# Rare-row search and gather moved into two existing stages, marking columns in a matrix of their own

### What is the reference?

```python
edge_index = jnp.stack([src, dst])
x = x + _L0_gnn_ref(_layernorm(x, axis=-1), edge_index, ...)
...
def _gnn_layer(x, row, col, W, b, g, beta):          # _L0_gnn: twice
    agg = jax.ops.segment_sum(x[col], row, num_segments=n)
    deg = jnp.maximum(jax.ops.segment_sum(ones, row, n), 1.0)[:, None]
    h = (x + agg / deg) @ W.T + b
    hn = (h - mean(h)) * rsqrt(var(h) + EPS) * g + beta
    return silu(hn)
...
def _gcn_conv(x, W, b, s, d, norm, n):               # _L1_gnn: three times
    h = x @ W
    return jax.ops.segment_sum(h[s] * norm[:, None], d, num_segments=n) + b
```

### What does the change do?

The search runs inside `rank_tables`, between the first memset and the running sum of the degrees on DVE; the gather for `by_dst` is issued there by POOL, and its masking stands at the end of DVE's program of that block. The gather for `by_src` is issued at the start of `sage_linear` with l = 1, its masking stands between the tenth and the eleventh of DVE's 25 tiles, and its store behind the load of x on SP. The marks go to DRAM once, as a matrix `m.marks` of 128 rows of 625 floats; every pass loads them by DMAs of their own, one behind each of the five loads of its first chunk, which are now 125 wide. The row pitch of `by_src` falls from 3150 to 3125 floats. `rare_rows` and the two blocks of `rare_rest` are gone.

```diff
-    m.by_src = nc.dram_tensor("by_src", (NBLK, P, NODES + RARE), F32, kind="Internal").ap()
+    m.by_src = nc.dram_tensor("by_src", (NBLK, P, NODES), F32, kind="Internal").ap()
+    m.marks = nc.dram_tensor("marks", (P, NBLK * RARE), F32, kind="Internal").ap()
...
     rank_tables(nc, m, r)
-    rare_rows(nc, m)
-    rare_rest(nc, m, m.by_dst, 0)
...
-    rare_rest(nc, m, m.by_src, 1)
     residual(nc, m, XN)
...
@@ rank_tables
             def _(sp):
                 sp.wait_ge(lifted, 1)
                 sp.dma_start(m.lows..., r.lows...).then_inc(sent, 16)
+                sp.wait_ge(marked, 1)
+                sp.dma_start(m.marks, marks).then_inc(marks_out, 16)
+                rest.store(sp)
+                sp.wait_ge(marks_out, 16)
                 sp.wait_ge(sent, 16)
+            def _(pool):
+                pool.wait_ge(indexed, 1)
+                rest.gather(pool)
             def _(pe):
+                pe.wait_ge(scanned, 1)
+                pe.matmul(pn[:B, 0:NBLK], m.cst[:B, C_STRICT:C_STRICT + B], upto, ...).then_inc(ahead_of, 1)
                 for q in range(4):
                     tr = pe.transpose(plow[:Q, q * P:(q + 1) * P], low[:, q * Q:(q + 1) * Q], ident)
...
+                pe.wait_ge(picked, 1)
+                pe.matmul(pn[:RARE, 64:66], rows, m.cst[:B, C_ONE:C_ONE + 2], ...).then_inc(numbered, 1)
                 pe.wait_ge(based, 1)
...
             def _(v):
+                v.memset(marks, 0.0)
                 link(v.memset(none, 0.0))
+                link(v.tensor_tensor(rare, m.deg, m.degmax, ALU.add))
+                link(v.tensor_scalar(rare, rare, 4096.0, None, ALU.is_gt))
+                v.tensor_tensor_scan(upto, rare, none, 0.0, ALU.add, ALU.add).then_inc(scanned, 1)
...
+                v.tensor_copy(m.rare, pn[:RARE, 64:66]).then_inc(indexed, 1)
                 link(v.tensor_tensor_scan(ahead, m.deg, none, 0.0, ALU.add, ALU.add))
...
                 v.tensor_scalar(r.rows, pe3[2][:, 0:NT1], 1.0, None, ALU.max)
+                rest.mask(v)
...
@@ class Rest (the three steps of rare_rest; the last column of rest is set to 0)
+    def mask(self, v):
+        v.memset(self.rest[:, NODES:NODES + 1], 0.0).then_inc(self.masked, 1)
+        v.wait_ge(self.gathered, 16)
+        v.tensor_scalar(rest.bitcast(I32), found.bitcast(I32), -4096, None, ALU.bitwise_and).then_inc(self.masked, 1)
+        v.wait_ge(self.masked, 2)
+        v.tensor_tensor(rest, found, rest, ALU.subtract).then_inc(self.done, 1)
+    def store(self, sp):
+        sp.wait_ge(self.done, 1)
+        sp.dma_start(self.m.rest[self.which], self.rest).then_inc(self.stored, 16)
+        sp.wait_ge(self.stored, 16)
...
@@ load_matrix
-        sp.dma_start(ring.of(s)[:, :, 0:wide].bitcast(F32), adram[..., c * CC:c * CC + wide]...)
+        sp.dma_start(ring.of(s)[:, :, 0:w].bitcast(F32), adram[..., c * CC:c * CC + w]...)
+        if i == 0:
+            sp.dma_start(ring.of(s)[:, :, w:w + RARE].bitcast(F32),
+                         m.marks[:, u * KS * RARE:(u + 1) * KS * RARE].rearrange("p (k s) -> p k s", s=RARE)
+                         ).then_inc(loaded[s % ring.n], 16)
...
@@ sage_linear
+        rest = Rest(m, m.by_src, 1, m.bufa[:, XW:])
+            if l == 1:
+                def _(pool):
+                    rest.gather(pool)
...
                     sp.dma_start(m.X..., m.a["x"]...).then_inc(back, 16)
+                    rest.store(sp)
                     sp.wait_ge(back, 16)
...
                 for t in range(NBLK):
+                    if l == 1 and t == 2 * TU:
+                        rest.mask(v)
                     v.wait_ge(product, t + 1)
```

More of the change, by code:

```diff
@@ L919, in rank_tables @@
         Q = NT1 // 4
+        space = Arena(m.bufb[:B, XW:])
+        rare, upto, place, row, rows = (space.take(B, [32])[:, 0:NBLK] for _ in range(5))
+        found = space.take(B, [NBLK, RARE])
+        marks = m.bufb[:, XW + space.at:XW + space.at + NBLK * RARE]
+        hot = marks[:B].rearrange("p (t s) -> p t s", s=RARE)
+        pn = m.psum("pn")
+        scanned, ahead_of, marked, picked, numbered, indexed, marks_out = (
+            sem(n) for n in ("scanned", "ahead_of", "marked", "picked", "numbered", "indexed", "marks_out"))
+        rest = Rest(m, m.by_dst, 0, m.bufa)
         with nc.Block() as block:
@@ L935, in _ @@
                           stop=True).then_inc(before, 1)
+                pe.wait_ge(picked, 1)
+                pe.matmul(pn[:RARE, 64:66], rows, m.cst[:B, C_ONE:C_ONE + 2], start=True, stop=True
+                          ).then_inc(numbered, 1)
                 pe.wait_ge(based, 1)
@@ L954, in _ @@
                 link = Chain(v, steps).link
+                v.memset(marks, 0.0)
                 link(v.memset(none, 0.0))
+                link(v.tensor_tensor(rare, m.deg, m.degmax, ALU.add))
+                link(v.tensor_scalar(rare, rare, 4096.0, None, ALU.is_gt))
+                v.tensor_tensor_scan(upto, rare, none, 0.0, ALU.add, ALU.add).then_inc(scanned, 1)
+                v.tensor_scalar(row, m.cst[:B, C_IOTA:C_IOTA + NBLK], float(P), m.cst[:B, C_ROW:C_ROW + 1], ALU.mult,
+                                ALU.add)
+                v.wait_ge(scanned, 1)
+                v.wait_ge(ahead_of, 1)
+                link(v.tensor_scalar(place, upto, pn[:B, NBLK - 1:NBLK], None, ALU.add))
+                link(v.tensor_tensor(place, place, rare, ALU.mult))
+                v.tensor_tensor(hot, m.cst[:B, C_IOTA + 1:C_IOTA + 1 + RARE].unsqueeze(1).broadcast_to([B, NBLK, RARE]),
+                                place.unsqueeze(2).broadcast_to([B, NBLK, RARE]), ALU.is_equal).then_inc(marked, 1)
+                v.wait_ge(marked, 1)
+                link(v.tensor_tensor(found, hot, row.unsqueeze(2).broadcast_to([B, NBLK, RARE]), ALU.mult))
+                v.tensor_reduce(rows[:, 0:RARE], found.rearrange("p t s -> p s t"), AX.X, ALU.add).then_inc(picked, 1)
+                v.wait_ge(numbered, 1)
+                v.tensor_copy(m.rare, pn[:RARE, 64:66]).then_inc(indexed, 1)
                 link(v.tensor_tensor_scan(ahead, m.deg, none, 0.0, ALU.add, ALU.add))
@@ L972, in _ @@
                 v.tensor_scalar(r.rows, pe3[2][:, 0:NT1], 1.0, None, ALU.max)
[L975 to L1024, removed]
@@ L1027, in rare_rest @@
-def rare_rest(nc, m, adram, which):
-    with nc.cleanup_on_exit():
-        sem = m.sem
-        wide = adram.shape[2]
[L1034 to L1055, removed]
@@ new lines, in _, with __init__, gather @@
+                rest.mask(v)
+class Rest:
+    def __init__(self, m, adram, which, space):
+        wide = adram.shape[2]
+        self.m, self.adram, self.which = m, adram, which
+        self.found, self.rest = space[:RARE, 0:wide], space[:RARE, wide:wide + NODES + 1]
+        self.gathered, self.masked, self.done, self.stored = (
+            m.sem(n) for n in ("gathered", "masked", "done", "stored"))
+    def gather(self, pool):
+        pool.indirect_dma_start(
+            out=self.found, out_offset=None, in_=self.adram.rearrange("k p w -> (k p) w"),
+            in_offset=bass.IndirectOffsetOnAxis(ap=self.m.rare[:, 0:1], axis=0)).then_inc(self.gathered, 16)
+    def mask(self, v):
+        rest, found = self.rest[:, 0:NODES], self.found[:, 0:NODES]
+        v.memset(self.rest[:, NODES:NODES + 1], 0.0).then_inc(self.masked, 1)
[7 more added lines that the diff above has]
+        sp.wait_ge(self.stored, 16)
@@ L2100, in _, with loads @@
                             ALU.subtract).then_inc(split, 1)
+def loads(s, n):
+    return sum(2 if t < NBLK // KS else 1 for t in range(s % n, s + 1, n))
 def load_matrix(sp, m, which, ring, used, loaded, rest, rest_in, finished):
```

13 lines of the change are left out of this document (8 added, 5 removed).

### Where does the old version spend its time?

The page is one execution under the profiler, slowest core; times in us unless marked ns, Lnnn a source line. Parts: engine busy times, 40 slices in busy tenths (PEclk is TensorE's granted clock), DMA queues, the critical chain, the costliest instruction groups (busy, mean ns, idle before and its releaser), DMA issues. The chain is left out here.

```text
span 6501.4 us, 70707 instructions
## 1 busy us (share of the span) xinstructions
PE 4503.3 (69%) x20351; PEld 3412.8 (52%) x20352; DVE 3106.9 (48%) x6863; ACT 1171.7 (18%) x2517; POOL 2017.1 (31%) x2179
## 2 busy tenths in 40 slices
PE   0330795959739398999786799566899755538386
PEld 0320453638626274878775455355677544426375
DVE  8940796984530512112312777787211422258712
ACT  0000461000012003003022233210333211110022
POOL 0777100100010260663343477600000077720043
PEclk9999997988859699999798899787899855569698
DMA  3000233628613170775466577564000067747156
GB/s 115 4 4 3 110 140 85 216 72 291 228 58 109 60 253 10 254 231 182 138 204 174 153 211 215 135 209 128 15 15 10 22 200 213 210 132 228 47 201 199
DMA packets 484271, 891.02 MB, mean 137 GB/s; under 512 B 77129, under 2 KB 379292, under 8 KB 480828
## 3 DMA queue, kind: packets, MB, share of 16 engines
q1 hardware_dynamic: 387340, 675.35, 31.9%
q0 software_dynamic: 94704, 210.61, 11.8%
q10 hardware_dynamic: 1950, 1.67, 0.1%
HBM read 636.42 MB, written 250.99 MB: 136 GB/s over the span
## 5 line engine op out<-in xcount | busy, mean ns | idle before, releaser
L830 POOL DMA_INDIRECT bufa<-tablea,list x832 | 787.9, 947 | 1364.7 <-DVEq L2972 998.4
L2194 PE MATMUL acc<-bufa_exact,x_res_exact 125*128 125x500 f32 (+1 forms) x1530 | 656.9, 430 | 59.0 <-DMA bufa_exact<-by_dst 38.5
L286 POOL DMA_INDIRECT edges_sorted<-list,slots x448 | 439.7, 982 | 507.8 <-POOLq L2656 263.7
L2194 PE MATMUL acc<-bufa_exact,bufb_exact 125*128 125x500 f32 (+1 forms) x1530 | 595.2, 390 | 0.0
L3275 PE MATMUL ps<-scratch,bufa 128*125 128x264 f32 x1664 | 402.6, 405 | 156.7 <-DVE bufa L855 85.5
L392 POOL DMA_INDIRECT edges<-scratch,slots x391 | 380.5, 973 | 282.1 <-DVE scratch L490 153.8
L3275 PEld LDWEIGHTS ps<-scratch,bufa 128*125 128x125 f32 x1664 | 323.8, 197 | 235.2 <-issue 173.1
L1851 DVE TENSOR_TENSOR bufb<-psy,bufb 128x256 f32<-128x256 f32 x160 | 67.9, 424 | 747.1 <-PE psy L1806 747.1
L2194 PEld LDWEIGHTS acc<-bufa_exact,x_res_exact 125*128 125x128 f32 x1530 | 316.8, 207 | 134.9 <-DMA bufa_exact<-by_dst 38.6
L1806 PE MATMUL psy<-bufb,bufa 128*128 128x256 f32 x1536 | 350.8, 384 | 19.4 <-ACT bufa L1826 19.0
L1795 PE MATMUL psh<-bufa,bufb 128*128 128x256 f32 (+1 forms) x1280 | 349.2, 428 | 6.5 <-DMA bufb<-in_L_ffn_b 4.8
(11 more groups left out here) (586 smaller groups left out, 8439.9 us busy)
## 6 DMA issues: line engine op xcount, KB each, us to landing
bufa_exact<-by_src SPq DMA_DIRECT2D x100, 1250.0 KB
passed<-bufa SPq DMA_DIRECT2D x208, 512.0 KB, 3.9
bufa<-passed SPq DMA_DIRECT2D x208, 512.0 KB, 4.4
bufa_exact<-by_dst SPq DMA_DIRECT2D x60, 1250.0 KB, 11.0
bufb<-in_L_ffn_W SPq DMA_DIRECT2D x128, 512.0 KB
by_dst<-bufa SPq DMA_DIRECT2D x50, 812.5 KB
by_src<-bufa POOLq DMA_DIRECT2D x30, 1250.0 KB
slot<-by_src SPq DMA_DIRECT2D x20, 1250.0 KB
```

What stands on the lines that cost most here:

```text
L286: pool.indirect_dma_start(out=m.lsorted, out_offset=bass.IndirectOffsetOnAxis(ap=m.slots[:, c:c + 1], axis=0), in_=m.list[:, c * PF:(c + 1 ...
L830: pool.indirect_dma_start(out=rows(t % RT), out_offset=None, in_=table, in_offset=bass.IndirectOffsetOnAxis(ap=lst[:, t, 0:1].bitcast(I32) ...
L2194: mm = pe.matmul(acc[i % 2][q][:, 0:wide], part[:, q * P:(q + 1) * P], ring.of(s)[:B, kk, 0:wide], start=(k == 0 and n == 0), stop=(k == N ...
```

### How fast was the old version?

| | us |
|---|---|
| median of 3 runs | 6519.46 (6517.71 to 6522.95) |
| the profiled execution, its own time | 6503.12 |
| its span from the first to the last instruction | 6501.4 |
| TensorE matmuls, busy | 4503.3 (69%) |
| VectorE, busy | 3106.9 (48%) |
| GpSimd, busy | 2017.1 (31%) |

### What did the forecast say?

The prediction took the touched blocks to be bound by chains of short steps with nearly every engine idle. -26.5 - 15.75 + 4.0 + 1.2 = -37.0 us off the 6519.46 median gave 6482.4 us, range 6470 to 6499.

### Did it help?

Faster: a run takes 0.67% less time than it did.

| | before | changed |
|---|---|---|
| median of 4 runs, us | 6521.2 (6517.71 to 6524.4) | 6477.68 (6476.19 to 6479.33) |
| ratio, 95% interval | | 0.9933 (0.9916 to 0.9951) |
| span of the profiled execution, us | 6501.4 | 6474.2 |

The changed kernel is 43.5 us faster (32 to 55 by the interval of the four runs). The forecast was 37, at 6482.4; the likeliest case's own range, 6474 to 6490, holds the measured time. The two profiled executions lie only 27 us apart, so the totals of single executions will not do; what the change is worth is read from the blocks it touches.

What follows compares the result with a forecast made beforehand.

Steps and rivals of the forecast that it cites:

- the likeliest case's own range: Whole kernel: the time if the main forecast holds without a rival, 6474 to 6490 us; chance 0.78.
- Term A: Rank tables to first pass: search and hidden gather shorten the way by 26.5 us, bounds 25 to 28.
- Term B: Between second sage_norm and residual: one block boundary replaces gather, masking and store, 15.75 us less, bounds 15.5 to 16.
- Term C: Second linear layer: store and gather share DMA engines with x's load, 4.0 us more, bounds 0 to 6.2.
- The cover of 3 us: Second linear layer: DVE has 3 us to spare, so its end, moved by 1.4, stays hidden.
- Term D: Pass starts: the marks' own loads cost 0.3 us in each of four GCN passes, 1.2 in all.
- the sign: GCN pass start: the first product was to come 3.9 to 4.1 us after the first load's issue.
- the marks add 8: GCN pass start: marks add 8 pieces per engine to the main load's 40, 0.28 us.
- The hidden delays: Two GraphSAGE passes: a few tenths of delay vanish because PE stands still for DVE anyway, 8.47 and 5.94 us.
- late gather: Second linear layer: gather lands only with x, next block 14.9 us later instead of 4.0; 6493 us, chance 0.09.
- costlier pieces: GCN pass starts: load pieces under 512 bytes cost double, 1.9 us a pass, 7.7 in all; 6489 us, chance 0.08.
- slower GCN passes from the pitch: GCN passes: by_src's new row pitch makes loads bind, losing 37 us or up to 130 (6612); chance 0.05.

Runs made afterwards that it cites:

- the second trace: The kernel before, unedited, run against itself for another trace of it: ratio 1.0003 (0.9992 to 1.0013).
- the repeated trace: The changed kernel run again without edit, beside the kernel before: 6476.6 against 6523.1 us, ratio 0.9933.
- the three comparisons: The changed kernel against the kernel before, three times without further edit: ratios 0.9933, 0.9933 and 0.9953.

### Why was the prediction right, point by point?

- **Term A, 26.5 less: 26.7 measured.** The shift of L959 was put at 5.1 and is 5.04; the masking needed no wait. The sum of rows held to 0.2. What it did not know is that one of its rows does not repeat: SP's wait for the marks' second store is 16.6 in one trace and 12.8 in another, so the term is 22.8 by the second trace, below its own bound of 25. A row of thousands of small stores deserved a range.
- **Term B, 15.75 less: 15.76.** One boundary, 0.70. In other traces the removed stretch was 16.9, so 16.2.
- **Term C, 4.0 more: 3.9,** and by its parts: 2.4 for the store (2.3 by SP's wait, 2.4 by moving it) and 1.6 for the gather (1.6, by what is left without the store). This part came out closer than it had a right to: that both crowd on x's engines was a choice between 0 and 6.2. The Trainium skill (DMA: Bandwidth & Descriptors, "Why a DMA increments its semaphore by 16 and not by 1") puts x and the store on the same few engines; the store's 2.3 behind x, and the linear block back at 30.52 once x's load was cut at row 112, agree with it. The 5.7 engines of the earlier trace rows hold the layer's weights too; from 1735 to 1750 us of that trace, with x alone, the share is 34.0% of 16, 5.4 engines, nearer to five. DVE's end moved by 2.8, not 1.4 (1727.32 - 1697.67 against 1753.0 - 1726.16): PE's pause was 1.79, not 1.4, and its first tiles came slower. The cover of 3 us was only just wide enough, and in the repeated trace, where DVE's end moved by 3.4, only SP's later end hid the rest.
- **Term D, 1.2 more: 0.6 by the first traces, 0.3 to 1.6 by all.** The four starts add up to 14.3 and 13.6 us in the two traces of the kernel before and to 14.9, 15.2 and 14.5 in the three of the change, so the forecast lies inside what was measured, but its working does not hold, and that it came out near is luck. In the first traces the start itself was 3.67 to 3.79 us after the issue, not the 3.9 to 4.1 that was to be the sign. The step that failed is "the marks add 8" pieces per engine. In DRAM a load of marks is 500 contiguous bytes per partition, but it lands in five slices of the ring, 100 bytes each. The three loads at the start of the second pass moved 3966 packets, where the earlier trace rows had 1998. The DMA queues of the changed kernel from 1440 to 1448 us (packets, MB, busy share of 16 engines):

```profile
DMA packets 3966, 1.17 MB, mean 146 GB/s; under 512 B 3966, under 2 KB 3966, under 8 KB 3966
...
q1 hardware_dynamic: 3966, 1.17, 69.2%
```

  The marks' 3 x 128 x 5 = 1920 pieces are nearly the whole of the 1968 more. So each load adds 40 pieces per engine instead of the 8 that were said; at the 34.5 ns taken for a piece that would have been 1.4 us a pass, 5.5 in all. The price was wrong the other way: 69.2% of 16 x 8 us are 88.6 engine microseconds, 22.3 ns a packet over both kinds and 19.7 more than in the earlier trace rows, 10 ns for each piece more if the main pieces cost what they did. No run takes the two kinds apart.
- **The hidden delays.** The first pass's first product came 5.50 us after the first issue instead of 3.56, 2 us later and not "a few tenths"; in the second pass it was 0.14. Why the first pass is so much later is not shown. It was hidden as said: PE's stand for DVE shrank from 8.47 to 6.53, and from that pass's first load to the next linear layer 311.4 us go by, before 311.6.
- **The rivals.** No late gather: DVE's masking follows the tenth tile at once in all traces of the change. No costlier pieces: at twice the price the GCN starts would have come 1.9 us later each; in the first traces they are later by 0.3 at most, and a packet took 22.3 ns, not 69. The rule of the Trainium skill (DMA: Bandwidth & Descriptors, "Specifications") speaks of line rate, not of a doubled price, and the trace agrees with it: 1.16 MB took 68.9 engine microseconds and 1.17 MB take 88.6, so the bytes moved per engine microsecond fell by a fifth. No slower GCN passes from the pitch: the first one takes 173.9, 174.0 and 173.8 us in the three traces of the change, 173.7 and 173.4 before, and PE waits for loads in it only at its start.
- **From the profiled execution to the median.** The 37 worked out from one trace were taken off the median; the three comparisons gave 43.5, 46.5 and 30.6 by their medians. What the parts do not explain changes sign between comparisons and is not settled beyond that.

### What carries over to other kernels?

A small block that ends with a store and a wait costs its whole chain; before moving the work, look at what the wait is for: here about three fifths of the first place (13.4 of 22.8, 17.2 of 26.7) was a store in 100-byte pieces that one contiguous matrix made disappear. When a transfer is moved under a longer one, ask which engines both use: it was free for the vector engine and still cost 3.9 us at the DMA, until the longer transfer was cut so that it kept more engines busy (59.7% of 16 instead of 32.0%). A contiguous source does not make large pieces if the destination is cut up.

### What did the runs show of the hardware that was not expected?

- Small pieces do not all cost the same: 100-byte stores to DRAM took 52.0 ns each, while loads of 500- and 100-byte pieces together took 22.3 ns each, less than the 34.5 ns of 600-byte loads. Whether the direction or the spacing in DRAM makes the difference, no run shows.
- Issuing a DMA can hold SP itself: the store behind x's load took 5.82 us to issue, against 0.28 once x was through, and the two parts of x's load 8.49 together. A queue that still works is not enough for it: behind x in two parts the store took 0.27, with 3.3 us of SP's wait for x still to come. What holds SP is not shown.
- The same 6400 small stores kept SP waiting 16.6 us in one execution and 12.8 in another, while the other touched stretches agreed within half a microsecond.
